# Output projection, norm and gating in one pass over all rows, main product and low-rank terms in a second pass

## The edit

`project_and_gate` and `mix_experts` become one function, `feed_forward`, one block with two passes. The first pass does the `wo` product, the norm, the transposition and the 160 columns for all tiles, and stores y, the two parts of the transposed y and the low-rank values to DRAM. The second pass loads them again and does the main product and the low-rank product in the same PSUM accumulators, adds y, and normalises. The low-rank product is now three float32r matmuls. `weight`, `lora_A`, `gw1`, `gw2` and the row vectors arrive transposed or joined, so nothing of them is transposed on the chip, and `weight` is split in steps of the first pass. Denominators are inverted in two parts, the 256 columns that tiles 0 and 1 need first. The first norm is applied on ScalarE. The loops over tiles are unrolled.

```diff
@@ the two functions are replaced by one @@
-def project_and_gate(nc, sem, keep, x, aT_d, wo, weight, lora_A, gw1, gb1, gamma, beta, gw2, gb2, den_d, rec_d, u_d):
-...
-def mix_experts(nc, sem, keep, u_d, lora_B, out):
-...
+def feed_forward(nc, sem, x, aT_d, wo, wT, ag, lora_B, gw2T_in, rows_in, den_d, rec_d, y_d, yTh_d, yTl_d, low_d, out):
+    EARLY = 2 * P
+...
+            def store_rec(i):
+                cols = slice(0, EARLY) if i == 0 else slice(EARLY, D)
+                sp.wait_ge(rec_done, i + 1)
+                sp.dma_start(flat(rec_d)[:, cols], rec_sb[:, cols]).then_inc(rec_stored[i], 16)
+                sp.wait_ge(rec_stored[i], 16)
+...
+            def load_yTB(t):
+                sp.wait_ge(yT_stored, 32 * (t + 1))
+                sp.dma_start(yTB_hi[t % TB].bitcast(F32), yTh_d[t, :, :, :]).then_inc(yTB_in[t % TB], 16)
+                sp.dma_start(yTB_lo[t % TB].bitcast(F32), yTl_d[t, :, :, :]).then_inc(yTB_in[t % TB], 16)
+...
+            for n in range(3):
+                load_wo(n)
+            store_rec(0)
+            load_a(0)
+            load_x(0)
+            for n in range(3, KC):
+                load_wo(n)
+            sp.wait_ge(a_lo_done, 1)
+            load_a(1)
+            load_x(1)
+...
+            for t in range(NT + 3):
+                if 3 <= t:
+                    u = t - 3
+                    sp.wait_ge(low_done, u + 1)
+                    sp.dma_start(low_d[u, :, :], low[u % 2][:, :]).then_inc(low_stored[u % 2], 16)
+                if 1 <= t and t + 1 < NT:
+                    sp.wait_ge(sum_done, t)
+                    load_x(t + 1)
+                if 2 <= t < NT + 2:
+                    u = t - 2
+                    sp.wait_ge(yT_lo_done, u + 1)
+                    sp.dma_start(yTh_d[u, :, :, :], yT_hi[:, :, :].bitcast(F32)).then_inc(yT_stored, 16)
+                    sp.dma_start(yTl_d[u, :, :, :], yT_lo[:, :, :].bitcast(F32)).then_inc(yT_stored, 16)
+                if 1 <= t <= NT:
+                    u = t - 1
+                    sp.wait_ge(y_done, u + 1)
+                    sp.dma_start(y_t[u, :, :], y[u % 2][:, :]).then_inc(y_stored[u % 2], 16)
+...
+                if t == NT - 1:
+                    sp.wait_ge(wo_done, NT - 1)
+                    load_yTB(0)
+                if t == NT:
+                    sp.wait_ge(wo_done, NT)
+                    load_yTB(1)
+                    sp.dma_start(lb_raw, lora_B.rearrange("e r o -> (e r) o")).then_inc(lb_in, 16)
+                    load_yTB(2)
+                    for u in range(YB):
+                        load_rest(u)
+...
+            for t in range(NT):
+                if t + TB < NT:
+                    sp.wait_ge(main_done, t + 1)
+                    load_yTB(t + TB)
+                if t >= 1:
+                    u = t - 1
+                    sp.wait_ge(res_done, u + 1)
+                    sp.dma_start(out_t[u, :, :], yB[u % YB]).then_inc(out_stored[u % YB], 16)
+                    if u + YB - 1 >= YB and u + YB - 1 < NT:
+                        sp.wait_ge(out_stored[(u - 1) % YB], 16 * ((u - 1) // YB + 1))
+...
+        @block.tensor
+        def _(pe):
+...
+            def main_half(t, half):
+                cols = slice(half * HALF, (half + 1) * HALF)
+                b = t % TB
+                if half == 0:
+                    pe.wait_ge(yTB_in[b], 32 * (t // TB + 1))
+                    if t < 2:
+                        pe.wait_ge(sum_done, NT - 1 + t)
+                    elif t == 2:
+                        pe.wait_ge(yT_lo_done, NT)
+                    else:
+                        pe.wait_ge(z_done, t - 2)
+                for k in range(KC):
+                    last = matmul3(pe, acc[b][:, half, :], yTB_hi[b][:, k, :], yTB_lo[b][:, k, :],
+                                   wm_hi[:, k, cols], wm_lo[:, k, cols], k == 0, False)
+                if half == 1:
+                    last.then_inc(main_done, 1)
+
+...
+            def lora(t):
+                pe.wait_ge(lwT_lo_done, t + 1)
+                if t == 0:
+                    pe.wait_ge(lb_lo_done, 1)
+                for half in range(2):
+                    cols = slice(half * HALF, (half + 1) * HALF)
+                    last = matmul3(pe, acc[t % TB][:, half, :], lwT_hi[t % 2][:, :], lwT_lo[t % 2][:, :],
+                                   lb_hi[:, cols], lb_lo[:, cols], False, True)
+                last.then_inc(lora_done, 1)
+...
+            first_wo()
+            for t in range(1, NT):
+                wo_half(t, 0)
+                if t >= 4:
+                    gate(t - 4)
+                wo_half(t, 1)
+                turn(t - 1)
+                if t >= 2:
+                    low_and_hidden(t - 2)
+                if t >= 3:
+                    turn_hidden(t - 3)
+            pe.wait_ge(wm_lo_done, KC)
+            main_half(0, 0)
+            gate(NT - 4)
+            turn(NT - 1)
+            low_and_hidden(NT - 2)
+            turn_hidden(NT - 3)
+            main_half(0, 1)
+            gate(NT - 3)
+            low_and_hidden(NT - 1)
+            main_half(1, 0)
+            turn_hidden(NT - 2)
+            turn_hidden(NT - 1)
+            main_half(1, 1)
+            gate(NT - 2)
+            gate(NT - 1)
+            main_half(2, 0)
+            pe.wait_ge(part_done, 1)
+            pe.matmul(sm_ps[:, 0:TOPK * E], ones[:, :], counts[:, :], start=True, stop=True
+                      ).then_inc(counts_ps_done, 1)
+            main_half(2, 1)
+            turn_low(0)
+            turn_low(1)
+            lora(0)
+            turn_low(2)
+            lora(1)
+            for t in range(3, NT):
+                main_half(t, 0)
+                lora(t - 1)
+                main_half(t, 1)
+                turn_low(t)
+            lora(NT - 1)
+...
+            def normalize(t):
+                act.wait_ge(var_done, t + 1)
+                act.activation(std[t % 2][:, :], mean_var[t % 2][:, 1:2], ACT.Sqrt, bias=eps[:, :]
+                               ).then_inc(std_done, 1)
+                act.wait_ge(shift_done, t + 1)
+                act.activation(y[t % 2][:, :], y[t % 2][:, :], ACT.Identity, bias=shift[t % 2][:, :],
+                               scale=rstd[t % 2][:, :]).then_inc(y_done, 1)
+...
+        @block.vector
+        def _(dve):
+...
+            def step(t):
+                if 1 <= t <= NT:
+                    residual(t - 1)
+                if 2 <= t < NT + 2:
+                    split_yT(t - 2)
+                if 1 <= t <= NT:
+                    scale_shift((t - 1) % 2, std_done, t, shift_done)
+                if t + 1 < NT:
+                    divide_a(t + 1)
+                if 3 <= t < NT + 3:
+                    hidden(t - 3)
+                if t + 1 < NT:
+                    split_a(t + 1)
+                if 3 <= t < NT + 3:
+                    hidden_out(t - 3)
+                if 4 <= t < NT + 4:
+                    route(t - 4)
+                for n in range(KC):
+                    if t == wm_step(n):
+                        split_wm(n)
+...
+            reciprocals(0)
+            for n in range(3):
+                split_wo(n)
+            divide_a(0)
+            split_a(0)
+            for n in range(3, KC):
+                split_wo(n)
+            reciprocals(1)
+...
+            weigh(0)
+            weigh(1)
+            split_low(0)
+            split_low(1)
+            weigh(2)
+            split_low(2)
+            add_rows(0)
+            scale_shift(0, z_std_done, 1, z_shift_done)
+            for t in range(1, NT):
+                if t >= 3:
+                    split_low(t)
+                if 2 <= t < NT - 1:
+                    weigh(t + 1)
+                add_rows(t)
+                scale_shift(t % 2, z_std_done, t + 1, z_shift_done)
+...
@@ build @@
-    u_d = dram("u", [N, D])
+    y_d = dram("y", [N, D])
+    yTh_d, yTl_d = dram("yT_hi", [N // P, P, KC, P]), dram("yT_lo", [N // P, P, KC, P])
+    low_d = dram("low", [N // P, P, E * R])
@@ kernel @@
+        "wT": ffn("weight").T,
+        "ag": _np.concatenate([ffn("lora_A").transpose(1, 0, 2).reshape(D, E * R), ffn("gw1").T], axis=1),
+        "gw2T": ffn("gw2").T,
+        "rows": _np.concatenate([ffn("gb1"), ffn("ln_gamma"), ffn("ln_beta"), ffn("gb2")])[None, :],
```

More of the change, by code:

```diff
@@ L780, in project_and_gate @@
         hid = [sb(f"p3_hid{i}", [P, GH]) for i in range(2)]
-        hidT = sb("p3_hidT", [GH, P])
+        hidT = [sb(f"p3_hidT{i}", [GH, P]) for i in range(2)]
         gates = sb("p3_gates", [P, E])
@@ L785, in project_and_gate @@
         top_at_f = sb("p3_top_at_f", [P, 8])
[L786 to L788 removed]
+        diff = sb("p3_diff", [P, NT])
+        onehot = sb("p3_onehot", [P, NT, TOPK, E])
+        counts = sb("p3_counts", [P, TOPK * E])
+        allowed = sb("p3_allowed", [P, TOPK, E])
+        exp_d = sb("p3_exp", [P, NT])
+        den = sb("p3_den", [P, NT])
+        prob = sb("p3_prob", [P, TOPK, NT])
+        weights = sb("p3_weights", [P, NT, E])
```

(273 more changed lines are left out.)

600 lines of the change are left out of this document (184 added, 416 removed).

## The program it belongs to

```python
x = _layernorm(x + attention(x, wq, wk, wv) @ wo)   # grouped heads, causal softmax
# feed-forward on xf = x as rows [4096, 1024]
h = xf @ gw1.T + gb1                                # 32 hidden gate values
h = relu(layernorm(h) * ln_gamma + ln_beta)
gates = h @ gw2.T + gb2                             # 8 experts
top_v, top_i = top_k(gates, 2)
top_g = softmax(top_v)
onehot = (top_i[..., None] == arange(8))
counts = onehot.sum(axis=0)                         # over all 4096 rows
allowed = (counts <= capacity)
w = einsum('nke,nk,ke->ne', onehot, top_g, allowed)
main = xf @ weight.T
tmp = einsum('ni,eir->enr', xf, lora_A) * w.T[:, :, None]
out = main + einsum('enr,ero->no', tmp, lora_B) / 16
x = _layernorm(x + out)
```

## Baseline

| | us |
|---|---|
| time, median of 3 | 3762.85 (3761.2 to 3764.45) |
| profiled execution, its time | 3766.68 |
| its span | 3764.9 |
| TensorE (PE) busy over the span | 3564.6 (95%) |
| VectorE (DVE) busy | 1984.9 (53%) |
| ScalarE (ACT) busy | 1455.4 (39%) |

### Its profile

One profiled execution on the slowest core, in us unless ns is written; L12 is line 12 of the kernel. 1 busy time (PEld: TensorE's weight loads), 2 busy tenths in 40 slices (PEclk: granted clock), 3 DMA queues, 4 the chain that ended last, 5 costly groups with the idle time before them and its releaser, 6 DMA issues. The chain is left out here.

```text
span 3764.9 us, 65632 instructions
## 1 busy us (share of the span) xinstructions
PE 3564.6 (95%) x26517; PEld 2461.4 (65%) x26517; DVE 1984.9 (53%) x3597; ACT 1455.4 (39%) x1821; POOL 1560.4 (41%) x676
## 2 busy tenths in 40 slices
PE   9999989999999999999999999999579999999964
PEld 7888875565555556555655655565368888888841
DVE  3221227666666666666666666666144444434348
ACT  3111103555555555555555555555421111111124
POOL 0000003777786778678777867875300000000000
PEclk9999988999999999999999999999889999999989
DMA  6343333111211111111111111100242323222136
GB/s 207 118 123 113 113 91 88 44 28 46 54 33 40 46 47 30 50 46 33 39 48 45 30 51 46 37 10 12 75 127 73 84 72 84 73 83 81 58 132 248
DMA packets 227557, 268.83 MB, mean 71 GB/s; under 512 B 60504, under 2 KB 146008, under 8 KB 227320
## 3 DMA queue, kind: packets, MB, share of 16 engines
q1 hardware_dynamic: 227320, 265.50, 24.3%
HBM read 167.38 MB, written 97.52 MB: 70 GB/s over the span
## 5 line engine op out<-in xcount | busy, mean ns | idle before, releaser
L674 DVE TENSOR_REDUCE p_part_max<-p_qm 128x1 f32<-128x512 f32 (+3 forms) x2240 | 1357.0, 668 | 720.9 <-PE p_qm L532 444.3
L503 POOL TENSOR_TENSOR p_psums<-p_psums,p_probs 128x1024 f32<-128x1024 f32 x560 | 1331.4, 2378 | 82.0 <-ACT p_probs L637 2.1
L637 ACT ACTIVATE p_probs<-p_km 128x1024 f32<-128x1024 f32 x1024 | 1032.0, 1024 | 546.2 <-PE p_km L556 443.3
L532 PE MATMUL p_qm<-p_k_st,p_q_st 96*128 96x512 f32 (+3 forms) x2560 | 918.4, 422 | 14.6 <-DMA p_q_st<-q_hi 10.7
L556 PE MATMUL p_km<-p_q_st,p_k_st 97*128 97x512 f32 x2048 | 715.3, 428 | 9.5 <-ACT p_probs L637 7.2
L532 PEld LDWEIGHTS p_qm<-p_k_st,p_q_st 96*128 96x128 f32 x2560 | 496.8, 197 | 230.5 <-DVE p_part_max L674 162.6
L32 POOL MEMSET p_ident<- 128x128 f32 x3 | 0.6, 204 | 1482.0 <-POOLq L746 929.0
L566 PE MATMUL p_o<-p_probs,p_v 128*32 128x256 f32 (+1 forms) x9216 | 584.6, 373 | 0.0
L556 PEld LDWEIGHTS p_km<-p_q_st,p_k_st 97*128 97x128 f32 x2048 | 355.5, 192 | 156.4 <-issue 110.9
L499 POOL TENSOR_TENSOR p_psums<-p_probs 128x1024 f32<-128x1024 f32 x95 | 226.3, 2382 | 506.9 <-ACT p_probs L637 506.9
L566 PEld LDWEIGHTS p_o<-p_probs,p_v 128*32 128x32 f32 x9216 | 271.5, 110 | 216.2 <-issue 62.7
(11 more groups left out here) (151 smaller groups left out, 3971.3 us busy)
## 6 DMA issues: line engine op xcount, KB each, us to landing
p_q_st<-q_hi SPq DMA_DIRECT2D x128, 256.0 KB, 4.7
p_x_raw<-in_xT SPq DMA_DIRECT2D x64, 256.0 KB, 3.2
q_hi<-p_out_hi SPq DMA_DIRECT2D x64, 256.0 KB, 2.0
q_lo<-p_out_lo SPq DMA_DIRECT2D x64, 256.0 KB, 2.3
p_q_st<-q_lo SPq DMA_DIRECT2D x64, 256.0 KB, 4.4
attended_T<-p_o_raw SPq DMA_DIRECT2D x128, 128.0 KB
p_a_raw<-attended_T SPq DMA_DIRECT2D x32, 512.0 KB, 4.3
p_recip<-reciprocals SPq DMA_DIRECT2D x128, 128.0 KB, 5.8
```

The costliest lines, as they stand in the source:

```text
L503: pool.tensor_tensor(sums[:, :, :], sums[:, :, :], probs[s % PB][:, :, :], ALU.add).then_inc(added, 1)
L532: last = pe.matmul(bank[:, x * keys:(x + 1) * keys], q_st[par][0:ROWS, c, h + x, sub * P:(sub + 1) * P], k_st[par][0:ROWS, j * CK:j * CK + ...
L637: act.activation(probs[s % PB][:, :, :].rearrange("p h q -> p (h q)"), km[s % 2][:, :, :].rearrange("p a b -> p (a b)"), ACT.Exp, scale=SC ...
L674: dve.reduce_max(part_max[c][:, h:h + heads, sub, j], qm[bank_of(i)][:, 0:item_width(i)].rearrange("p (h k) -> p h k", h=heads), AX.X).the ...
```

## Forecast, written ahead of the run

The prediction took TensorE to pace both passes, hiding VectorE's last-stage work. Savings of about 70 us (last stage), 34 us (opening) and 8 us (idle rests), together 112 us, gave 3651 us, range 3634 to 3685.

## On the chip

The edit saved 3.5% of the run time.

The changed kernel takes 3631.67 us (median of 4, 3630.88 to 3634.23) against 3762.42 us before (median of 4, 3761.2 to 3764.45): ratio 0.9651, 95% interval 0.9638 to 0.9664. That is 130.8 us less.

A forecast was written before the change was run, and what follows sets the result against it.

The forecast's parts named there:

- The opening: Start of the gating stage: with no weight to transpose, the stretch from 2700 shrinks from 79 to 45 us, saving 34 us.
- The last stage goes under TensorE: Both passes: TensorE paces each tile and covers VectorE's 3.75 us in the second; the last stage's 139 us saves about 70.
- the small terms: Smaller pieces of the sum: 0.3 us a transpose, 4 us idle between passes, a 12 us tail, 8 us gating-stage idle.
- The cost of a product: Main matmuls of both passes: 48 of 512 columns, three every 0.70 us, cost 11.2 us of TensorE.
- A transpose in the second pass: Second pass, each tile: 0.3 us for a transpose, within 12.9 us of TensorE a tile.
- The idle time between the passes: Where the weights of the experts are formed: an estimated 4 us idle.
- the tail: End of the changed kernel: an estimated 12 us.
- The idle time inside the gating stage: Idle rests inside the gating stage: give back about 8 us more.
- The strongest way to the other side: First pass: if loads or buffers set its pace at 19.5 us a tile, about 3780 us; slower overall given 0.03.

## Afterwards

### Why the forecast had the main cause right and the size too small

**The main cause of the 130.8 us.** The last stage of the kernel before, 139 us, was paced by VectorE's sum and norm, 3.75 us a tile, with TensorE half idle. The change puts that work beneath the matmuls of the main product, 12.5 us a tile, and leaves of the 139 us only 192 low-rank matmuls (44 us at 0.229), under 3 us of idle time between the passes, 4 us for the transposes of the second pass, and 9 us of tail beyond its last matmuls. That is about 79 us less, as a sum of times in the traces; no run made this part of the change alone. That VectorE's work is hidden after the change is shown by a run: with the statistics of every tile of the second pass taken twice more, 75 us of VectorE work, the changed kernel took 3635.0 us instead of 3631.67. The opening, the time from attention's last output to the product of the second tile, gives 35.1 us, and a shorter interval between the large matmuls, which nobody wrote into the change, about 13.

**The last stage goes under TensorE: right, and worth more than forecast.** The forecast was that TensorE paces a tile in both passes, and that 70 us are saved from the stage. In the middle of each pass TensorE is busy 100 us of 100; the stage gave about 79 us, for the reasons under the small terms.

**The opening: right in size.** The forecast was 34 us; the stretch from attention's last output to the second tile's product went from 80.6 to 45.5. One reading in it was off: what TensorE begins near 2737 in the kernel before are transpositions of `weight`, and the first product comes at 2742.1. The forecast also gave the whole saving the short reason that no weight is left to transpose, and that is not most of it. With `weight` given transposed and nothing else changed, the kernel before saved 7.9 us after attention, in one run. The rest must come from what else the change does there: x and the staging of weights no longer share buffers, `weight` is loaded and split during the first pass, and the reciprocals that the first tiles need are ready after 1.75 us of VectorE instead of 6.6. How the rest divides among these was not measured.

**The cost of a product: wrong, and the step that failed.** The forecast took the 48 matmuls of a product at 0.2333 us each, 11.2 us, from the trace before and used it for both passes. That interval was no property of the matmul. With 560 cycles of 2.4 GHz before, it was 550 (0.2293 us) in most of the changed kernel and 544 to 546 in a third of the second pass. That is about 6 us for the `wo` products of the first pass and 8 for the products of the second, with the low-rank ones: together about 14 of the 17 us by which the forecast missed the time from the second tile on (891.0 us, forecast 908). The cause is where the two operands of a matmul start in SBUF. In the kernel before, one started at a multiple of 64 bytes and the other 32 bytes past one; after, both start 32 bytes past. Four runs bear it out. With 32 unused bytes put between them in the kernel before, and its loops untouched, the interval went from 560 to 545 cycles and the kernel to 3742.33 us, 19.8 us less. With the transposed operands of the changed kernel moved to multiples of 64, the interval went back to 560 and the time up by 8.3 us, in one run. With all tiles moved together by 32 bytes, in either kernel, the interval stayed and the times were 3764.09 and 3630.55 us. Why one pair of equal offsets gives 550 and another 545 is open, and no offset other than 0 and 32 was tried.

Against the kernel before with equal offsets, the change as written saves 3742.33 - 3631.67 = 110.7 us; the forecast was 112. That these lie so close is partly luck: the changed kernel runs most products at 550 cycles and that one at 545, and the small terms below went both ways.

**The small terms.** A transpose in the second pass was put at 0.3 us, and a tile of it, 54 matmuls and the transpose, took 12.4 to 12.5 us where 12.9 was forecast. Over 32 tiles that is some 14 us, of which 8 are the shorter interval and 6 the transpose, which cost about 0.1 us. The idle time between the passes, 4 us in the forecast, was under 3, and the tail 9 instead of 12. The idle time inside the gating stage was to give back 8 us and gave less: TensorE stood idle 8.0 us of it before and 5.1 us in the two passes after, 2.8 of that between the passes, so about 6 us came back. At the second tile the granted clock was 0.50 up to 2744.4, and the 48 matmuls of its product started over 13.7 us, where the next product took 10.9 and the same product before the change 12.3.

**The strongest way to the other side: did not come.** It was that loads or buffers would set the pace of the first pass, at 19.5 us a tile. The first pass does move more, 229 GB/s from 3000 to 3100 against 79 before, and VectorE waited for the attended values and reciprocals by up to 7.3 us at a time. With a tile of 15.2 us TensorE never waited for a transfer after the opening.

**A range that was too narrow.** The range allowed 17 us downward for a sum with 3264 matmuls in it, where 2% of the interval is 15 us.

### What to carry to other kernels

When a stage is paced by VectorE with TensorE half idle, and the stage before it is paced by TensorE with VectorE half idle, put them into one loop, and price the result by TensorE's matmuls alone plus a tail. Read the interval between matmuls in every stage of a trace: where the same shape shows 544 cycles in one stage and 560 in another at the same granted clock, look at the start addresses of both operands; here 32 bytes of padding were worth 0.5%. When a forecast carries an interval over to a kernel whose tiles lie elsewhere, widen the range by that 2 to 3%.

### What the runs showed of the hardware

The interval between float32r matmuls of 128 x 128 by 512 columns at full clock was 560 cycles of 2.4 GHz wherever one operand started at a multiple of 64 bytes and the other 32 bytes past one, and 544 to 550 where both had the same offset: in the projections 544, in the kernel before with padding 545 to 546, in the changed kernel 550 for two pairs of buffers and 544 to 546 for the third. It made no difference whether the common offset was 0 or 32. The Trainium skill, in "SBUF — State Buffer", section "Operand start alignment", requires a start at a multiple of the element size, and says that this is about legality, not speed; here all starts are legal, and the speed differs by 3%.
